# Attention on eight cores: value products of an odd unit issued before the next score products

**Profiler page.** One profiled execution on the slowest core, in us unless ns is written; L12 is line 12 of the kernel. 1 busy time (PEld: TensorE's weight loads), 2 busy tenths in 40 slices (PEclk: granted clock), 3 DMA queues, 4 the chain that ended last, 5 costly groups with the idle time before them and its releaser, 6 DMA issues.

```text
span 234.0 us, 4728 instructions; the slowest of 8 cores (230.0 to 234.0 us)
## 1 busy us (share of the span) xinstructions
PE 217.7 (93%) x1774; PEld 170.2 (73%) x1774; DVE 176.2 (75%) x322; ACT 157.7 (67%) x277; POOL 71.8 (31%) x91
## 2 busy tenths in 40 slices
PE   2699999999799999799999999999999999999991
PEld 1499889986599898566676767676767667667680
DVE  0457893359824666999989899889898888986854
ACT  2536778036680132999998998989989969977610
POOL 8100483048810660006022031031220310470362
PEclk9999999999999999999999999999999999999997
DMA  5999950000024404781011010010110100010012
GB/s 122 279 275 316 326 119 3 3 0 0 0 59 100 103 16 109 181 202 48 22 35 37 0 48 22 10 51 14 34 35 3 51 20 0 0 41 9 0 48 90
DMA packets 14501, 16.55 MB, mean 71 GB/s; under 512 B 2960, under 2 KB 11152, under 8 KB 14480
## 3 DMA queue, kind: packets, MB, share of 16 engines
q1 hardware_dynamic: 14480, 16.26, 25.4%
HBM read 8.39 MB, written 1.05 MB: 40 GB/s over the span
## 4 chain that ended last, share of the span: by engine, by line
PE 83%; DVE 8%; DMA 3%; ACT 2%; issue 1%; SPq 1%; POOL 0%; POOLq 0%; DVEq 0%
PE PS L581 26%; PE PS L760 25%; PE PS L774 12%; PE PS L729 11%; PE PS L679 3%; DMA xTin<-in_xT 3%; PE PS L601 2%; DVE nr L1171 2%; PE PS L794 2%; DVE PS L1080 1%; ACT nr L971 1%; DVE rel L1074 1%; DVE pt L1256 1%; SPq L398 1%; PE PS L640 1%
## 5 line engine op out<-in xcount | busy, mean ns | idle before, releaser
L1171 DVE CUSTOM_DVE_ANT_0 nr<-PS,negmask 128x1024 f32<-128x1024 f32 x64 | 77.7, 1217 | 2.4 <-issue 1.0
L971 ACT ACTIVATE nr<-nr,least 128x1024 f32<-128x1024 f32 x64 | 73.5, 1149 | 3.3 <-DVE least L1171 2.4
L760 PEld LDWEIGHTS PS<-ident,nr 128*128 128x128 f32 x512 | 56.2, 141 | 21.7 <-issue 14.7
L760 PE MATMUL PS<-ident,nr 128*128 128x128 f32 x512 | 69.2, 278 | 2.2 <-DVE qlo L1129 1.4
L1256 DVE COPY pt<-PS 128x512 f32<-128x512 f32 x56 | 38.6, 689 | 9.9 <-PE PS L760 9.5
L1003 ACT ACTIVATE pt<-PS 128x512 f32<-128x512 f32 x64 | 38.0, 594 | 11.2 <-PE PS L760 11.2
L729 PE MATMUL PS<-KS,QS 128*128 128x512 f32 x128 | 45.1, 433 | 0.0
L515 POOL TENSOR_TENSOR rrow<-rowsum,minus 128x8 f32<-128x8 f32 (+1 forms) x8 | 12.5, 1562 | 78.3 <-ACT nr L971 78.3
L774 PE MATMUL PS<-pt,vs 128*32 128x256 f32 x448 | 30.2, 385 | 0.0
L581 PE MATMUL PS<-v0h,rel 128*128 128x256 f32 x128 | 23.8, 284 | 0.0
L581 PE MATMUL PS<-G,xT 128*128 128x512 f32 x96 | 22.5, 391 | 0.1
(11 more groups left out here) (101 smaller groups left out, 260.4 us busy)
## 6 DMA issues: line engine op xcount, KB each, us to landing
negmask<-in_adj SPq DMA_DIRECT2D x4, 1024.0 KB, 13.5
KS<-k SPq DMA_DIRECT2D x16, 128.0 KB
KS<-k SPq DMA_DIRECT2D x24, 64.0 KB, 2.0
QS<-QO SPq DMA_DIRECT2D x48, 32.0 KB, 1.9
xTin<-in_xT SPq DMA_DIRECT2D x4, 256.0 KB, 6.5
xs<-in_x SPq DMA_DIRECT2D x1, 1024.0 KB, 15.5
QS<-qlo SPq DMA_DIRECT2D x24, 32.0 KB, 1.9
out<-x SPq DMA_DIRECT2D x3, 256.0 KB, 2.2
```

The lines of the kernel that those rows point to most:

```text
L760: last = nc.tensor.transpose(PS[:, turn_bank((half, u)), i * P:(i + 1) * P], nr[:, u % NRING, t * P:(t + 1) * P], ident[:])
L971: act.activation(nr[:, u % NRING], nr[:, u % NRING], ACT.Exp, bias=least[:, u:u + 1], scale=-1.0, accum_out=rowsum[:, u:u + 1]).then_inc(p ...
L1171: v.tensor_tensor_reduce(out=nr[:, u % NRING], in0=PS[:, k:k + 2].rearrange("p k n -> p (k n)"), in1=negmask[:, q0 // P + qi], scale=1.0, ...
```

**Old kernel.**

| what | value |
|---|---|
| time, median of 3 runs | 236.43 us (236.14 to 237.03) |
| profiled execution: its time, and its span | 236.16 us, 234.0 us |
| TensorE matmul busy, of the span | 217.7 us (93%) |
| VectorE, ScalarE, GpSimd busy | 176.2, 157.7, 71.8 us |
| 120 to 212 us: TensorE busy, VectorE, ScalarE | 91.77, 81.43, 81.73 us of 92.00 |
| 120 to 212 us: granted TensorE clock | 1.00 |
| mask step of a unit (VectorE L1171), mean | 1217 ns, 64 times |
| copy of half b (VectorE L1256), mean | 689 ns, 56 times |
| transposes of the units (TensorE L760), busy | 69.2 us, 512 instructions |
| scores (L729), busy | 45.1 us, 128 instructions |
| value products (L774), busy | 30.2 us, 448 instructions |

**Task.**

```python
# layer 1, after a masked, normalised q k^T v layer 0 and a layernorm
q = (x @ Wq + bq).reshape(b, n, H, HD)          # n = 1024, H = 8, HD = 32
k = (x @ Wk + bk).reshape(b, n, H, HD)
v = (x @ Wv + bv).reshape(b, n, H, HD)
scores = jnp.einsum('bqhd,bkhd->bhqk', q, k) / jnp.sqrt(jnp.float32(HD))
scores = scores + (1.0 - adj)[None, None, :, :] * -1000000000.0
attn = jax.nn.softmax(scores, axis=-1)
out = jnp.einsum('bhqk,bkhd->bqhd', attn, v).reshape(b, n, d)
return out @ Wo + bo
```

**Change tried.** At the odd units of the groups 1 to 6 (24 places), TensorE's list has the value products right behind the unit's transposes and ahead of the scores of u + 3. Before, they stood behind those scores. All other engines' programs are as they were.

```diff
                 if g == LAST - 1 and r == 1 or g == LAST and r == 2:
                     project_out(g - LAST + 1)
 
+                if 1 <= g < LAST and r % 2 == 1:
+                    for t in range(r - 1, r + 1):
+                        outputs(g - 1, t)
                 if u + 3 < UNITS:
                     score(u + 3)
                 if g >= 1 and r == rowsums_at(g):
...
                     turn_rowsums(g - 1)
-                if 1 <= g < LAST and r % 2 == 1:
-                    for t in range(r - 1, r + 1):
-                        outputs(g - 1, t)
                 if g == LAST:
```

**Effect.** The edit cost 2.0% of the run time.

The changed kernel took 240.81 us (median of 4, 240.41 to 242.33) against 236.28 us of the kernel before on the same chip (235.81 to 237.03): a ratio of 1.0201, interval 1.0166 to 1.0237. It is 4.5 us slower, where +1.1 was forecast, and outside the range. All ratios here are estimated from the fast runs alone and aren't the quotient of the two medians beside them.

A forecast was written before the change was run, and what follows sets the result against it. TensorE was taken to set the time; its reordering (0.3 us), waits for VectorE's bank read (1) and for ScalarE (0.2) made +1.5 us at the upper side, +1.1 likely: 237.5 us, range 235.9 to 239.6.

The forecast's parts named there:

- What bounds the kernel: Between 120 and 212 us: TensorE sets the time, busy 91.77 of 92.00 us, with the chain of waits through it alone.
- The cost of the order: On TensorE at 24 places: transposes save 0.15 us, scores pay about 0.20; net 0 to 1.2 us, taken as 0.3.
- The bank read at r = 1: Groups 2 to 5: value products ready at 142.64 us wait for VectorE until near 142.8; 0.2 to 0.3 each, 1 us in all.
- an allowance of 0.2 us for everything else: On ScalarE: exponentials come later and use up nearly all of their slack; 0.2 us allowed.
- upper side: Whole kernel: the sum of the reordering and the waits, +1.5 us.
- the likely 1.1: Whole kernel: the likely value of the sum, +1.1 us, giving 237.5 us.
- The way to the other side: At 24 places scores start cheaply behind value products, saving 3.6 us, waits absorbed: 232.8 us; faster by over 0.5%: 0.12.

**Why the prediction was wrong.**

The forecast was 237.5 us, +1.1, with a range up to 239.6. The kernel took 240.81, +4.5. The direction was right, the size was not.

**What bounds the kernel.** The step said that TensorE sets the time and that the cost is its own reordering plus what the other engines make it wait. That held. In the kernel before, the chain of waits runs through TensorE alone from 138 to 150 us, and there, in the old order of products, an earlier read of the value bank by VectorE and a later turn of the row sums changed nothing (ratio 0.9996, interval 0.9965 to 1.0026).

**The cost of the order.** The step put it between 0 and 0.05 us at each of 24 places, up to 1.2 us, and took 0.3 without giving a reason. It is 0.04, 1.0 us in all. Transposes come 0.15 cheaper behind scores (0.87 for 1.02), scores dearer behind value products (0.66 for 0.47). With the bank read earlier, the row sums later and group 6 back in the old order, no wait of the change is left, and the kernel is 0.7 us slower (ratio 1.0028, interval 1.0001 to 1.0055) with 20 such places. The number of changes between full-width products and the four-column-group ones is the same in both orders. By the Trainium skill, "TensorEngine Tiling (Array Packing)", Key Properties, changing the tiling mode drains TensorE; the traces are in line with it, with 0.15 us more for transposes (1.02 for 0.87) and 0.19 for scores (0.66 for 0.47) right behind such a change, in a chain that has no other idle time there. What the order changes is only who pays.

**The bank read at r = 1.** The step said that VectorE's mask step, copy and read of the value bank would end after the value products, moved ahead, are ready, for 0.2 to 0.3 us in four groups, 1 us in all. The mechanism was right, and it measured 0.35, 1.4 in all. The step's own times gave only 0.16 (142.8 less 142.64), or 0.20 if the scores are put at its own 0.47 + 0.20 instead of 0.63. They also lacked the 0.14 us that the chain shows from the end of the read to the start of the products (143.64 to 143.78). With VectorE's read put ahead of the mask step in the changed kernel, the transposes-to-products time fell from 1.32 to 0.96 us, and 1.40 us of the stretch from r = 4 of group 1 to the last stage came back.

**The step that failed: an allowance of 0.2 us for everything else.** The prediction said that ScalarE's exponentials use up nearly all of their slack, and allowed 0.2 us. It didn't ask which banks the transposes need. They need one that ScalarE or VectorE has emptied, and a late mask step makes both copies late. The distance to the unit that had the bank isn't the same everywhere: the row sums take one turn in the ring of three banks, and the unit behind them gets the banks of the unit just before; in group 6 each half has a fixed bank at every unit. These are the places where the slack was gone: 0.29 us in each of the groups 1 to 5, and 1.0 us in group 6, 2.4 us where 0.2 were allowed. With the row sums turned one unit later, where value products lie between giver and receiver, 1.54 us of the stretch came back. With this and the earlier read of the value bank the kernel was 2.1 us over the one before (ratio 1.0090, interval 1.0060 to 1.0120), and with group 6 back in the old order as well 0.7, where the changed kernel on the same chip was 4.4. The 1.0 us of group 6 is read from the trace: no run took out its waits alone.

**The sum.** The terms 0.3, 1 and 0.2 add to the 1.5 that the prediction called its upper side; nothing in it leads to the likely 1.1. Against the three terms the order came out 0.7 us dearer, the bank read 0.4, and everything else 2.2.

**The way to the other side.** The prediction's rival was that scores start behind value products as cheaply as behind transposes (0.47 us) and that the waits are absorbed, for 232.8 us. They take 0.66, and the waits were not absorbed.

So the main cause of the measured outcome is not TensorE's own time but its waits for PSUM banks (the value bank at r = 1, and the banks of the transposed halves): about 3.8 of 4.7 us in the trace. On one chip the kernel was 4.4 us slower with them, and 0.7 us with the two edits that take them out of the groups 1 to 5 and group 6 in the old order. The scores feed the mask step on VectorE. Ending about 1.2 us later in TensorE's list (1.00 for the value products ahead of them, and 0.66 instead of 0.47 for themselves), they leave VectorE idle first (15.9 us of idle time ahead of the mask step for 2.4, though 7.7 of it stood ahead of its copies before) and late afterwards, and TensorE meets the late copies one or two units on.

What stays open: the timed ratios of the two kernels with the new order at half of the places, r = 3 and 7 or r = 1 and 5 (3.4 and 2.7 us), are above what their traces show (2.2 and 2.3). The interval of the second reaches its trace (from 1.7 us), that of the first just misses it (from 2.3 us), and this was not followed further.

**What to carry to other kernels.**

When one engine is full, an order that only swaps two of its pieces still moves the start of every piece that the other engines live on. The piece that feeds them (here the scores) belongs ahead of the one whose result is needed much later (the value products). To price such a swap, list for each buffer that the full engine writes who empties it and how many units lie between, at the irregular places first: an extra user in the ring, fixed buffers at the end. A slack that looks nearly used up in the regular unit is gone there. Waits that need two conditions, a late read and an early write, don't show when each half of a change is tried alone.

**What the runs showed of the hardware.**

In the chain of waits transposes behind scores take 0.87 us and scores behind transposes 0.46 to 0.48; a change between 128-column and 32-column weights costs 0.15 us more when it leads to transposes (1.02), and 0.19 when it leads to scores (0.66 against 0.47). The prediction had put this last one at 0.20, from two products of 256 columns that took 0.44 us behind value products, less half of 0.47, and that came out.

The profile can book as "issue" the idle time of an engine that waits for its input: 14.6 of the 15.9 us ahead of the mask step are, though the late mask steps begin 0.17 to 0.18 us after the end of their scores in the chain (141.46 after 141.29, 145.68 after 145.51, 149.56 after 149.38).
